# x centred before its deviation is known, and the deviation put into the placed queries: attention and expert FFN on eight cores

## The chip, the cores and the metric

The kernel runs on all eight NeuronCores of one Trainium2 chip (two dies of four cores). Each core computes 128 of the 1,024 rows of the output, with no exchange between cores. The metric is the device time in microseconds of the slowest core; lower is better.

Five engines work side by side, each through its own list of instructions in order: TensorE (PE; its weight loads are PEld), VectorE (DVE), ScalarE (ACT), GpSimd (POOL) and SyncE (SP). They wait for one another by semaphores. Transfers are issued by an engine's queue and land later.

## What is computed

One layer: normalized x attends to a context, the result is added to x, and a mixture-of-experts FFN of the normalized sum is added to that. Cut to what matters:

```python
def _layernorm(x, axis=-1, eps=1e-05):
    m = jnp.mean(x, axis=axis, keepdims=True)
    v = jnp.var(x, axis=axis, keepdims=True)
    return (x - m) / jnp.sqrt(v + eps)

# _L0_xattn_ref: 16 heads of 8, query = _layernorm(x), key = value = ctx
        Q = split_heads(query @ w_q.T)
        K = split_heads(key @ w_k.T)
        V = split_heads(value @ w_v.T)
        scores = jnp.einsum('bhqd,bhkd->bhqk', Q, K) / jnp.sqrt(jnp.asarray(D_K, dtype=Q.dtype))
        scores = jnp.where(mask[:, None, :, :] == 0, -1000000000.0, scores)
        attn = jax.nn.softmax(scores, axis=-1)
        out = jnp.einsum('bhqk,bhkd->bhqd', attn, V)
        out = out.transpose(0, 2, 1, 3).reshape(b, s, D_MODEL)
        return out @ w_o.T + b_o
...
    x = x + _L0_xattn_ref(_layernorm(x, axis=-1), ctx_1024, ctx_1024, mask_BxSxS2_ik0, ...)
    x = x + _L0_ffn_ref(_layernorm(x, axis=-1), ...)
    return x
```

x is (4, 256, 128), ctx (4, 256, 128), the mask (4, 256, 256) of int32. The FFN has 32 experts of hidden width 64, of which 8 are taken, and a shared one of 128; its code is not touched.

## The kernel before

Each core takes one batch's half: 128 query rows, 256 keys, all 16 heads. All is in SBUF at once, and nothing is tiled over time but the heads: eight units `u` of two heads each, in two batches of four units. The order of every engine's work is the order of its code block; semaphores are set by hand.

**Transfers.** SP's queue issues, in this order, x (L214), qpack (L215: identity, the 0/1 placing columns, W_q), mask (L216), vpack (L217: W_v, W_o, the router's weights), rows (L218: the bias b_o and the router's bias, spread over the partitions) and the three FFN weights. ScalarE's queue issues kpack (L454: the context turned, W_k).

**Start.** VectorE takes mean and variance of x (L511, L512), adds eps (L513); GpSimd raises it to -1/2 (L235, `rstd`); VectorE makes `xn` = (x - mean) * rstd (L515). TensorE runs keep-awake products (L327) of constants, nine of them, then the K product (L332), four more keep-awake products, turns `xn` (L336), and multiplies W_q by it (L338). In between VectorE copies the turned xn with the factor 1/sqrt(8), `QSCALE` (L537). GpSimd makes the bf16 `bias` of the mask: -2^100 where it is 0 (L238).

**Placed queries.** The Q product's result is in `q_place` (PSUM). A head has only 8 of the 128 rows, so four heads of a 32-row group share it: VectorE multiplies it by 0/1 columns into `q_placed`, 128 x 4 x 128, two quarters in each of two instructions (L522). Scores of unit `u`, head `i` are then a product of 32 rows of `q_placed` with `kT` (L275), added in PSUM to the bias, which a product of `identb` with `bias` puts there first (L262, one for each unit). The first four units' biases stand ahead of the first eight score products.

**Attention.** VectorE takes the row maxima of a unit's scores (L528, `minus_top`), ScalarE the exponentials with their sums (L466, sixteen), TensorE turns them (L289), VectorE or ScalarE copies them out (L534, L472), TensorE sums the values (L316). `v_place` is spread into `v_wide` by VectorE (L549).

**Output product.** `xb` = x + b_o is made by GpSimd (L243). To have the second norm's centred input without a detour, the kernel also needs `xb_centred` and `wo_centred`, xb and W_o less their row means. VectorE takes those means (L578, L579, L582, L584) between its copies, GpSimd subtracts them (L246, L249). TensorE uses them at L381 and L385. The FFN follows.

## Time and profile before

| | us |
|---|---|
| median of 3 runs | 39.38 (39.18 to 39.40) |
| the profiled execution | 39.21 |
| its span, slowest core (core 6) | 37.3 |
| its span, fastest core (core 7) | 36.2 |

| engine, core 6 | busy us | share of the span | instructions |
|---|---|---|---|
| PE | 33.2 | 89% | 273 |
| PEld | 23.9 | 64% | 273 |
| DVE | 22.1 | 59% | 70 |
| ACT | 16.1 | 43% | 50 |
| POOL | 6.4 | 17% | 15 |

A busy share is a mean over parts with different limits, and TensorE's holds the keep-awake products, which compute nothing. What a part waits for is read from the chain of waits and the timeline. The clock that the throttle granted is 1.000 on all cores in this profile.

### The profile page before, as it was taken

Reading aid. Unit: us, or ns where it says so; the run is one execution under the profiler, and the core shown is the slowest. Engines: PE = TensorE matmul, PEld = TensorE weight load, DVE = VectorE, ACT = ScalarE, POOL = GpSimd, SP = SyncE. Lnnn points to the kernel's source line nnn. Section 1 sums busy time; section 2 is a strip of 40 time slices with the busy share of each in tenths; the row PEclk is TensorE's granted clock in tenths of the full one; section 3 lists DMA queues with packets and bytes.
Section 4 is the critical chain, followed back from the end, with each engine's and each line's share of the span. In section 5 each row is a group of like instructions: output and inputs, shape, how many; then the busy total and the mean of one; then the engine's idle time right before and its main releaser. Section 6 shows DMA issues by size and latency. Waiting matters only on the chain.

```text
span 37.3 us, 746 instructions; the slowest of 8 cores (36.2 to 37.3 us)
## 1 busy us (share of the span) xinstructions
PE 33.2 (89%) x273; PEld 23.9 (64%) x273; DVE 22.1 (59%) x70; ACT 16.1 (43%) x50; POOL 6.4 (17%) x15
## 2 busy tenths in 40 slices
PE   1999999959999999999999969999999979999500
PEld 1333152244667557896659749999999959999300
DVE  0006230038099999999997352488885789796300
ACT  0780004000019999999990031795406594000000
POOL 4900504700040000000191006000000019100000
PEclk9999999999999999999999999999999999999999
DMA  0087878878979999998620000001000000000011
GB/s 0 13 263 243 69 123 63 57 79 234 301 289 308 364 308 308 308 345 364 261 83 28 0 0 0 0 0 26 0 0 0 0 0 0 0 0 0 0 40 31
DMA packets 1443, 4.21 MB, mean 113 GB/s; under 512 B 160, under 2 KB 1056, under 8 KB 1056
## 3 DMA queue, kind: packets, MB, share of 16 engines
q1 hardware_dynamic: 1296, 3.97, 39.2%
q10 hardware_dynamic: 144, 0.20, 1.6%
q8 instruction: 2, 0.03, 0.3%
q14 instruction: 1, 0.01, 0.1%
HBM read 4.10 MB, written 0.07 MB: 112 GB/s over the span
## 4 chain that ended last, share of the span: by engine, by line
PE 65%; DVE 24%; ACT 2%; issue 2%
PE s_ps L327 14%; DVE minus_top L528 12%; PE o_ps L428 10%; PE s_ps L410 10%; PE t_ps L402 10%; DVE probT L534 6%; PE o_ps L316 4%; PE t_ps L332 3%; PE s_ps L275 3%; PE s_ps L262 2%; ACT gate L497 2%; PE t_ps L338 1%; PE s_ps L378 1%; PE t_ps L393 1%; DVE v_wide L549 1%
## 5 line engine op out<-in xcount | busy, mean ns | idle before, releaser
L466 ACT ACTIVATE prob<-s_ps,minus_top 128x256 f32<-128x256 f32 x14 | 6.5, 506 | 4.7 <-DVE minus_top L528 4.7
L327 PE MATMUL s_ps<-const-bfloat16-1.0 128*32 128x512 bf16 x13 | 5.4, 582 | 0.8 <-PEq L710 0.8
L528 DVE TENSOR_REDUCE minus_top<-s_ps 128x2 f32<-128x512 f32 x7 | 4.4, 681 | 1.2 <-PE s_ps L275 1.2
L402 PE MATMUL t_ps<-x2T,wg_sb 128*128 128x128 f32 x34 | 4.5, 278 | 0.2 <-ACT gate L497 0.2
L402 PEld LDWEIGHTS t_ps<-x2T,wg_sb 128*128 128x128 f32 x34 | 4.1, 192 | 0.4 <-ACT gate L497 0.4
L327 PEld LDWEIGHTS s_ps<-const-bfloat16-1.0 128*32 128x32 bf16 x13 | 1.6, 133 | 3.8 <-issue 3.8
L428 PE MATMUL o_ps<-wd_sb,hid 128*128 128x128 f32 x34 | 4.0, 276 | 0.0
L410 PE MATMUL s_ps<-x1cT,wu_sb 128*128 128x128 f32 x32 | 3.9, 278 | 0.0
L428 PEld LDWEIGHTS o_ps<-wd_sb,hid 128*128 128x128 f32 x34 | 3.9, 192 | 0.0
L497 ACT ACTIVATE gate<-t_ps 128x512 f32<-128x512 f32 (+2 forms) x6 | 2.7, 472 | 2.6 <-PE t_ps L402 2.6
L410 PEld LDWEIGHTS s_ps<-x1cT,wu_sb 128*128 128x128 f32 x32 | 3.7, 192 | 0.0
L275 PE MATMUL s_ps<-kT,q_placed 32*128 32x256 f32 x28 | 3.4, 401 | 0.0
L466 ACT ACTIVATION_READ_ACCUMULATOR prob<-s_ps,minus_top 128x1 f32 x14 | 3.4, 240 | 0.0
L608 DVE TENSOR_TENSOR hid<-gw_sb,s_ps 128x512 f32<-128x512 f32 (+1 forms) x5 | 2.8, 580 | 0.4 <-POOL gw_sb L257 0.3
L275 PEld LDWEIGHTS s_ps<-kT,q_placed 32*128 32x128 f32 x28 | 2.1, 184 | 1.3 <-issue 1.2
L289 PE MATMUL t_ps<-q_in,prob 128*128 128x128 f32 x16 | 2.6, 285 | 0.0
L616 DVE TENSOR_TENSOR gw_sb<-s_ps,gate 128x512 f32<-128x512 f32 (+1 forms) x4 | 2.2, 554 | 0.6 <-ACT gate L497 0.6
L257 POOL TENSOR_TENSOR gw_sb<-gate,up_sb 128x512 f32<-128x512 f32 x1 | 1.3, 1276 | 7.4 <-ACT gate L497 7.4
L289 PE MATMUL s_ps<-q_in,prob 128*128 128x128 f32 x16 | 2.4, 280 | 0.0
L289 PEld LDWEIGHTS t_ps<-q_in,prob 128*128 128x128 f32 x16 | 1.7, 140 | 1.0 <-DVE v_wide L549 0.4
L316 PE MATMUL o_ps<-probT,v_wide 128*32 128x128 f32 x64 | 2.3, 277 | 0.0
L262 PE MATMUL s_ps<-bias,identb 128*128 128x512 bf16 x7 | 2.2, 379 | 0.0
(106 smaller groups left out, 44.2 us busy)
## 6 DMA issues: line engine op xcount, KB each, us to landing
wg_sb<-in_wgT SPq DMA_DIRECT2D x1, 1088.0 KB, 11.5
wu_sb<-in_wuT SPq DMA_DIRECT2D x1, 1088.0 KB, 14.4
wd_sb<-in_wdT SPq DMA_DIRECT2D x1, 1088.0 KB, 16.5
k_in<-in_kpack ACTq DMA_DIRECT2D x1, 192.0 KB, 2.7
v_in<-in_vpack SPq DMA_DIRECT2D x1, 144.0 KB, 5.1
q_in<-in_qpack SPq DMA_DIRECT2D x1, 130.0 KB, 2.6
mask_sb<-in_mask SPq DMA_DIRECT2D x1, 128.0 KB, 4.5
row_sb<-in_rows SPq DMA_DIRECT2D x1, 80.0 KB, 7.9
```

Source lines behind the costliest of these rows:

```text
L262: nc.tensor.matmul(place, identb[:, :], bias[:, :].unsqueeze(1).broadcast_to([P, heads, S]), start=True, stop=False, skip_group_check=True)
L275: last = nc.tensor.matmul(s_place(BATCH * b + j, i), q_placed[rows_of, UH * b + i, :], kT[rows_of, :], start=False, stop=True, skip_group_ ...
L289: last = nc.tensor.transpose(t_place(u, i)[:, c, :], prob[:, u, i, c * P:(c + 1) * P], ident)
L316: last = nc.tensor.matmul(o_ps[ROWS * r:ROWS * (r + 1), 0:P], v_wide[:, c, slot * P + ROWS * r:slot * P + ROWS * (r + 1)], probT[:, u, c, ...
L327: nc.tensor.matmul(bank[0:ROWS, :], ones[:, 0:ROWS], ones, start=True, stop=True, skip_group_check=True)
L402: last = nc.tensor.matmul(g_place(k)[:, i * P:(i + 1) * P], wg_sb[:, (first + i) * P:(first + i + 1) * P], x2T[:, :], start=True, stop=True)
L410: last = nc.tensor.matmul(u_place(k)[:, i * P:(i + 1) * P], wu_sb[:, (first + i) * P:(first + i + 1) * P], (x1cT if k else x2T)[:, :], sta ...
L428: last = nc.tensor.matmul(o_ps[:, 0:D], hid[:, k, i * P:(i + 1) * P], wd_sb[:, first + i, :], start=(k == 0), stop=(k == NFG - 1 and i == ...
L466: nc.scalar.activation(prob[:, u, i, :], s_place(u, i), ACT.Exp, bias=minus_top[:, h:h + 1], accum_out=z[:, r, slot:slot + 1]).then_inc(p_ ...
L497: nc.scalar.activation(gate[:, k, 0:count * P], g_place(k), ACT.Silu).then_inc(gate_ready, 1)
L528: nc.vector.tensor_reduce(minus_top[:, UH * u:UH * (u + 1)], s_bank(u).rearrange("q (i k) -> q i k", k=S), AX.X, ALU.max, negate=True).the ...
L608: nc.vector.tensor_tensor(hid[:, k, 0:count * P].rearrange("f (i t) -> f i t", t=P), gw_sb[:, k, 0:count * P].rearrange("f (i t) -> f i t" ...
```

## The change

**Transfers.** x is the only transfer of the first slot; kpack, now with W_q and the placing columns (322 KB), comes second on SP's queue and mask third, then the FFN weights. vpack and rows go to ScalarE's queue, behind its table load. qpack is gone: GpSimd makes the identity twice (f32 and bf16) with affine selects over a tile of ones.

**Norm of x.** VectorE makes `xc` = x - mean, and only then adds eps to the variance. TensorE turns `xc`. `rstd` is turned apart: a transpose of rstd spread over 128 columns gives `rstdT`, whose column q holds query q's value in every row. ScalarE copies both out. `q_placed` = q_place * placing column (which now holds 1/sqrt(8)) * rstdT, in four instructions, one for each quarter.

**Bias.** VectorE makes it of the mask, ahead of the placings. Unit 0's bias product stays ahead of the scores; for units 1, 2 and 3 the scores open the group and the bias is added behind them (`BIAS_LATER`).

**Keep-awake products.** Seven instead of nine, and none behind K's.

**Means of xb and W_o.** GpSimd halves both rows by adding, 64, 32, ... 1, and multiplies by 1/128; then it centres both. VectorE's four statistics operations are gone.

```diff
-WARM, FILL_COUNT = 9, 4
+WARM = 7
+BIAS_LATER = (1, 2, 3)
...
             sp.dma_start(x_sb[:, :], x).then_inc(d_x, 16)
-            sp.dma_start(q_in[:, :], qpack).then_inc(d_q, 16)
+            sp.dma_start(k_in[:, :], kpack).then_inc(d_k, 16)
             sp.dma_start(mask_sb[:, :], mask).then_inc(d_mask, 16)
-            sp.dma_start(v_in[:, :], vpack).then_inc(d_v, 16)
-            sp.dma_start(row_sb[:, :], rows.partition_broadcast(P)).then_inc(d_rows, 16)
...
+            nc.gpsimd.memset(all_ones[:, :], 1.0).then_inc(ones_set, 1)
             nc.gpsimd.memset(minus_half[:, :], -0.5)
+            pool.wait_ge(ones_set, 1)
+            nc.gpsimd.affine_select(out=ident, in_=all_ones[:, :], pattern=[[-1, P]], compare_op=ALU.is_equal, fill=0.0,
+                                    base=0, channel_multiplier=1).then_inc(ident_set, 1)
+            nc.gpsimd.affine_select(out=identb[:, :], in_=all_ones[:, :], pattern=[[-1, P]], compare_op=ALU.is_equal, fill=0.0,
+                                    base=0, channel_multiplier=1).then_inc(ident_set, 1)
             nc.gpsimd.memset(v_wide[:, :, :], 0.0)
...
-            pool.wait_ge(d_mask, 16)
-            nc.gpsimd.tensor_scalar(bias[:, :], mask_sb[:, :], 0.0, MASKED, ALU.is_equal,
-                                    ALU.mult).then_inc(bias_ready, 1)
...
+            half = D // 2
+            pool.wait_ge(d_v, 16)
+            nc.gpsimd.tensor_tensor(halves[:, 1, :], wo[:, 0:half], wo[:, half:D], ALU.add).then_inc(halved, 1)
             pool.wait_ge(d_x, 16)
             pool.wait_ge(d_rows, 16)
             nc.gpsimd.tensor_tensor(xb[:, :], x_sb[:, :], bo_rows, ALU.add).then_inc(xb_ready, 1)
...
+            while half > 1:
+                half //= 2
+                pool.wait_ge(halved, steps)
+                nc.gpsimd.tensor_tensor(halves[:, :, 0:half], halves[:, :, 0:half], halves[:, :, half:2 * half],
+                                        ALU.add).then_inc(halved, 1)
+                steps += 1
+            pool.wait_ge(halved, steps)
+            nc.gpsimd.tensor_scalar(means[:, :], halves[:, :, 0], 1.0 / D, None, ALU.mult).then_inc(means_ready, 1)
...
                     for j in groups:
                         rows_of = slice(ROWS * j, ROWS * (j + 1))
                         last = nc.tensor.matmul(s_place(BATCH * b + j, i), q_placed[rows_of, UH * b + i, :], kT[rows_of, :],
-                                                start=False, stop=True, skip_group_check=True)
-                        if i == UH - 1:
+                                                start=(i == 0 and BATCH * b + j in BIAS_LATER),
+                                                stop=(BATCH * b + j not in BIAS_LATER), skip_group_check=True)
+                        if i == UH - 1 and BATCH * b + j not in BIAS_LATER:
                             last.then_inc(s_ready[j], 1)
...
-            act.dma_start(k_in[:, :], kpack).then_inc(d_k, 16)
 
             nc.scalar.activation(tiny[:, :], ones[:, 0:1], ACT.Exp)
-
+            act.dma_start(v_in[:, :], vpack).then_inc(d_v, 16)
+            act.dma_start(row_sb[:, :], rows.partition_broadcast(P)).then_inc(d_rows, 16)
+
+            act.wait_ge(xcT_ps, 1)
+            nc.scalar.activation(xcT[:, :], xcT_place, ACT.Copy).then_inc(xcT_ready, 1)
+            act.wait_ge(rstdT_ps, 1)
+            nc.scalar.activation(rstdT[:, :], rstdT_place, ACT.Copy).then_inc(rstdT_ready, 1)
             act.wait_ge(k_ps, 1)
...
+            def place_queries(t):
+                nc.vector.scalar_tensor_tensor(out=q_placed[:, t, :], in0=q_place, scalar=place_rows[:, t:t + 1], in1=rstdT[:, :],
+                                               op0=ALU.mult, op1=ALU.mult).then_inc(q_placed_ready, 1)
```

TensorE from its first product to the value product, before. Names: `s_ps`, `t_ps`, `o_ps` are PSUM banks, `q_in` holds the identity and W_q, `k_in` the context and W_k.

```order
L327 MATMUL s_ps<-const-bfloat16-1.0 32x512 x9
L332 MATMUL t_ps<-k_in 128x256 [waits loaded_k]
L327 MATMUL s_ps<-const-bfloat16-1.0 32x512 x4
L336 MATMUL t_ps<-q_in,xn 128x128 [waits xn_ready,loaded_q]
L338 MATMUL t_ps<-xnT,q_in 128x128 [waits xnT_ready]
L262 MATMUL s_ps<-bias,identb 128x512 [waits bias_ready,identb_ready]
L262 MATMUL s_ps<-bias,identb 128x512 x3
L275 MATMUL s_ps<-kT,q_placed 128x256 [waits q_placed_ready,kT_ready]
L275 MATMUL s_ps<-kT,q_placed 128x256 x7
L349 MATMUL t_ps<-v_in,k_in 128x128 [waits q_placed_ready,loaded_v]
```

And in the changed kernel, where `k_in` holds W_q as well:

```order
L340 MATMUL s_ps<-const-bfloat16-1.0 32x512 x7
L346 MATMUL t_ps<-ident,xc 128x128 [waits xc_ready,ident_set]
L348 MATMUL t_ps<-k_in 128x256 [waits loaded_k]
L350 MATMUL o_ps<-ident,rstd 128x128 [waits rstd_ready]
L352 MATMUL t_ps<-xcT,k_in 128x128 [waits xcT_ready]
L277 MATMUL s_ps<-bias,identb 128x512 [waits bias_ready]
L287 MATMUL s_ps<-kT,q_placed 128x256 [waits q_placed_ready,kT_ready]
L287 MATMUL s_ps<-kT,q_placed 128x256 x3
L287 MATMUL s_ps<-kT,q_placed 128x256 [waits q_placed_ready]
L287 MATMUL s_ps<-kT,q_placed 128x256 x3
L277 MATMUL s_ps<-bias,identb 128x512 x3
L363 MATMUL t_ps<-v_in,k_in 128x128 [waits q_placed_ready,loaded_v]
```

K's product is no longer between two rows of keep-awake products; the turn of x stands ahead of it, that of rstd behind it, and the scores wait for each pair of placings apart.

VectorE from its first operation to the first row maximum, before:

```order
L511 BN_STATS stats<-x_sb 128x6 [waits loaded_x]
L512 BN_AGGR mean_var<-stats 128x2 [waits dve_step]
L513 TENSOR_SCALAR vareps<-mean_var 128x1 [waits dve_step]
L515 TENSOR_SCALAR xn<-x_sb,mean_var,rstd 128x128 [waits rstd_ready]
L518 CAST identb<-q_in 128x128 [waits loaded_q]
L537 TENSOR_SCALAR xnT<-t_ps 128x128 [waits xnT_ps]
L522 TENSOR_TENSOR q_placed<-t_ps,q_in 128x256 [waits q_ps]
L522 TENSOR_TENSOR q_placed<-t_ps,q_in 128x256
L528 TENSOR_REDUCE minus_top<-s_ps 128x2 [waits s_ready_of_row_group_0]
```

and in the changed kernel:

```order
L530 BN_STATS stats<-x_sb 128x6 [waits loaded_x]
L531 BN_AGGR mean_var<-stats 128x2 [waits dve_step]
L532 TENSOR_SCALAR xc<-x_sb,mean_var 128x128 [waits dve_step]
L533 TENSOR_SCALAR vareps<-mean_var 128x1
L535 TENSOR_SCALAR bias<-mask_sb 128x256 [waits loaded_mask]
L538 SCALAR_TENSOR_TENSOR q_placed<-t_ps,k_in,rstdT 128x128 [waits q_ps,rstdT_ready]
L538 SCALAR_TENSOR_TENSOR q_placed<-t_ps,k_in,rstdT 128x128 x3
L543 TENSOR_REDUCE minus_top<-s_ps 128x2 [waits s_ready_of_row_group_0]
```

The wait for the mask has come to VectorE, ahead of the placings; the copy of the turned x has left it.

GpSimd at its start, before:

```order
L228 MEMSET minus_half 128x1
L229 MEMSET v_wide 128x1088
L230 MEMSET gscore 128x6
L231 MEMSET gtake 128x6
L235 ISA
L235 TENSOR_TENSOR rstd<-vareps,minus_half 128x1 [waits var_ready,pool_set]
```

and in the changed kernel, where an instruction without a name of its own (ISA) stands ahead of the selects:

```order
L229 MEMSET all_ones 128x128
L230 MEMSET minus_half 128x1
L232 ISA
L232 AFFINE_SELECT ident<-all_ones 128x128 [waits ones_set]
L234 AFFINE_SELECT identb<-all_ones 128x128
L236 MEMSET v_wide 128x1088
L237 MEMSET gscore 128x6
L238 MEMSET gtake 128x6
L242 TENSOR_TENSOR rstd<-vareps,minus_half 128x1 [waits var_ready,pool_set]
```

v_wide's memset and the power now stand behind two selects.

## Rows read from the trace of the kernel before

**Rows 1.** the page's head

```profile
span 37.3 us, 746 instructions; the slowest of 8 cores (36.2 to 37.3 us)
```

**Rows 2.** chain that ended last, core 6: start us, us, what

```profile
0.76 4.00 PE s_ps L327 x9
4.76 1.15 PE t_ps L332 x2
...
8.36 0.86 PE s_ps L262 x4
...
10.31 0.16 DVE minus_top L528
```

**Rows 3.** timeline of core 6, 0 to 10 us: start us, us, engine, line, operation

```profile
1.14 0.43 SPq L215 DMA_DIRECT2D q_in<-in_qpack  x1
...
1.15 1.28 ACT L456 ACT_TABLE_LOAD   x1 [1.15 <-PEq L710]
...
3.04 0.29 DVE L511 BATCH_NORM_STATS2 stats<-x_sb 128x6 f32<-128x128 f32 x1 [3.04 <-DMA x_sb<-in_x]
...
3.58 0.15 DVE L513 TENSOR_SCALAR vareps<-mean_var 128x1 f32<-128x1 f32 x1
...
3.89 0.55 POOL L235 TENSOR_TENSOR rstd<-vareps,minus_half 128x1 f32<-128x1 f32 x1 [2.06 <-DVE vareps L513]
...
4.47 0.35 DVE L515 TENSOR_SCALAR xn<-x_sb,mean_var,rstd 128x128 f32<-128x128 f32 x1 [0.73 <-POOL rstd L235]
...
6.15 1.09 POOL L238 TENSOR_SCALAR bias<-mask_sb 128x256 bf16<-128x256 int32 x1 [1.72 <-DMA mask_sb<-in_mask]
...
7.16 0.33 PE L336 MATMUL t_ps<-q_in,xn 128*128 128x128 f32 x1
...
7.87 0.49 PE L338 MATMUL t_ps<-xnT,q_in 128*128 128x128 f32 x2 [0.38 <-DVE xnT L537]
...
9.15 1.15 PE L275 MATMUL s_ps<-kT,q_placed 32*128 32x256 f32 x16
```

**Rows 4.** timeline of core 6, attention, 11 to 22 us

```profile
11.04 0.47 ACT L466 ACTIVATE prob<-s_ps,minus_top 128x256 f32<-128x256 f32 x1 [4.70 <-DVE minus_top L528]
...
17.79 0.56 ACT L466 ACTIVATE prob<-s_ps,minus_top 128x256 f32<-128x256 f32 x1
...
21.19 0.39 PE L381 MATMUL t_ps<-q_in,xb_centred 128*128 128x128 f32 x2
```

**Rows 5.** timelines: core 7's first maximum; core 3's chain and first maximum

```profile
9.14 0.69 DVE L528 TENSOR_REDUCE minus_top<-s_ps 128x2 f32<-128x512 f32 x1 [1.16 <-PE s_ps L275]
...
1.61 5.05 DMA mask_sb<-in_mask
...
10.10 0.69 DVE L528 TENSOR_REDUCE minus_top<-s_ps 128x2 f32<-128x512 f32 x1 [1.99 <-PE s_ps L275]
```

**Rows 6.** groups by line and form, core 6: busy us, mean ns | idle before

```profile
L592 DVE TENSOR_TENSOR oT<-o_ps,zT 128x128 f32<-128x128 f32 x1 | 0.3, 291 | 0.8 <-PE o_ps L316 0.8
...
L243 POOL TENSOR_TENSOR xb<-x_sb,row_sb 128x128 f32<-128x128 f32 x1 | 0.5, 452 | 3.3 <-DMA row_sb<-in_rows 3.3
```

**Rows 7.** DMA issues: KB each, us to landing; q_in, v_in core 6; then 4; 7

```profile
v_in<-in_vpack SPq DMA_DIRECT2D x1, 144.0 KB, 5.1
q_in<-in_qpack SPq DMA_DIRECT2D x1, 130.0 KB, 2.6
...
row_sb<-in_rows SPq DMA_DIRECT2D x1, 80.0 KB, 8.8
...
mask_sb<-in_mask SPq DMA_DIRECT2D x1, 128.0 KB, 3.5
```

**Rows 8.** L327 after 4.7 us, core 6, then core 1: ns min/median/max, starts

```profile
L327 PE MATMUL s_ps<-const-bfloat16-1.0 x5: 378/543/635, 4.1 to 6.8; 128*32 128x512 bf16 x5
...
L327 PE MATMUL s_ps<-const-bfloat16-1.0 x4: 378/380/389, 5.0 to 5.7; 128*32 128x512 bf16 x4
```

**Rows 9.** busy time by stretch, core 6 (PE, PEld, DVE, ACT, POOL, clock, DMA)

```profile
9.20:13.90 4.70, 4.69 (x41) 2.96 (x40) 3.59 (x8) 2.86 (x13) 0.45 (x1) 1.00 0.98 317
```

More of the change, by code:

```diff
@@ L62, in head_at, with build @@
     return GH * (u % BATCH) + UH * (u // BATCH) + i
-def build(nc, x, kpack, qpack, vpack, rows, mask, wgT, wuT, wdT, out):
+def build(nc, x, kpack, vpack, rows, mask, wgT, wuT, wdT, out):
     with ExitStack() as ctx:
@@ L109, in build @@
         zT, oT = sb("zT", [P, P]), sb("oT", [P, P])
-        xb_stats, xb_mean_var, xb_centred = sb("xb_stats", [P, 6]), sb("xb_mean_var", [P, 2]), sb("xb_centred", [P, D])
-        wo_stats, wo_mean_var, wo_centred = sb("wo_stats", [P, 6]), sb("wo_mean_var", [P, 2]), sb("wo_centred", [P, D])
+        halves, means = sb("halves", [P, 2, D // 2]), sb("means", [P, 2])
+        xb_centred, wo_centred = sb("xb_centred", [P, D]), sb("wo_centred", [P, D])
         x1, x1cT = sb("x1", [P, D]), sb("x1cT", [P, P])
@@ L705 @@
             "x": a["x"][b, q],
[L706 removed]
+            "kpack": np.concatenate([a["ctx_1024"][b].T, a["L0_xattn_w_k"].T, a["L0_xattn_w_q"].T, places], 1),
             "mask": a["mask_BxSxS2_ik0"][b, q],
```

107 lines of the change are left out of this document (46 added, 61 removed).

## The prediction

> **What bounds the kernel now.** I read the head of the page first, for the frame: the profiled execution took 39.21 us, its slowest core, core 6, has a span of 37.3 us, the fastest 36.2 [rows 1]; 1.91 us lie around the span. Then the chain of waits of core 6 [rows 2]. The reader should see in it that up to 10.31 us it is nearly all TensorE: nine keep-awake products, the K product, more keep-awake products, the turn of xn, the Q product, four bias products, the first scores. At 10.31 VectorE's first row maximum starts, and the attention proper with it.
>
> The timeline tells what those pieces wait for. The variance of x is known at 3.58, GpSimd's power runs from 3.89 to 4.44, xn is ready at about 4.8, but TensorE turns it only at 7.16, because K and the keep-awake products stand ahead of it. The mask is there at about 6.1, and GpSimd takes 1.09 us to make the bias of it [rows 3].
>
> The attention part is paced by ScalarE: its sixteen exponentials start at 11.04, the last at 17.79 [rows 4], so (17.79 - 11.04) / 15 = 0.45 us apart, with no hole. What starts the first maximum earlier therefore moves all that follows, one for one. The cores bear it out: on core 7 the first maximum starts at 9.14, which is 1.17 before core 6's 10.31, and the spans are 36.2 and 37.3, 1.1 apart [rows 1, 2, 5].
>
> Not every core is bound alike. On core 3 the mask, issued at 1.61, lands 5.05 later, at 6.66, and stands in the chain; its first maximum starts at 10.10 [rows 5]. So two paths count: TensorE's queue (core 6) and the mask (core 3).
>
> **Core 6, part by part.** The statistics of x start at 3.04, the mean is there at 3.58, and the centring, with the 0.35 us of the like-sized xn, ends at 3.93 [rows 3]. Seven keep-awake products instead of nine, 0.43 apart (nine in 4.00 us with the tail of the last [rows 2]), free TensorE at 0.76 + 7 x 0.43 = 3.77. The turn of x starts at 3.97. A turn took 0.33 at 7.16 [rows 3]; here TensorE may be at its lower level, so 0.33 to 0.66, and I take 0.5. ScalarE copies it in 0.29 (the nearest row is VectorE's product of this size from PSUM [rows 6]), beside the K product. That keeps the 1.15 of the chain's piece [rows 2]: 4.3 to 5.45. K's data now come in one piece of 322 KB, second on SP's queue; with x these are 386 KB, as many as x, k and q were on two queues, and q, issued at 1.14 in that place, landed after 2.6, at 3.7 [rows 3, 7]. So no wait.
>
> The power starts up to 0.35 later than before, since vareps now stands behind the centring: 4.24 to 4.79, with its 0.55 [rows 3]. K hides that until 5.45. Then the turn of rstd, 5.45 to 5.95, its copy by ScalarE to 6.25, and the Q product behind the turn, 0.49 at 7.87 [rows 3] and up to 0.98 at half the rate: 5.8 to 6.8. K's copy is queued behind the other two and ends by 6.7: hidden. The bias is made by VectorE once the mask is in: 6.13 plus 0.35 (as xn) to 0.55 is 6.5 to 6.7: hidden by the Q product as well. The price of one placing of 128 columns lies between 0.29 [rows 6] and 0.35 [rows 3]; I take 0.3, as it has the first row's shape. First score: 6.8 + 0.3 + 0.05 = 7.15. From first score to first maximum it was 10.31 - 9.15 = 1.16 [rows 2, 3], and the eight score products of that stretch stay. First maximum at 8.3: a gain of 2.0. Three of the four bias products of the chain's 0.86 [rows 2] now come behind the scores, hidden by the first maximum; uncovered they would cost 0.64.
>
> **TensorE's level** takes part of this back. On core 6 the nine keep-awake products of 512 columns ran 0.43 apart, 1.2 GHz; four bias products of that width took 0.86 at 8.36 [rows 2], 2.4 GHz. Of core 6's keep-awake products after 4.1 us the longest took 635 ns and the shortest, at the end, 378; on core 1, from 5.0 on, all took 378 to 389 [rows 8]. The rise thus came near 6.6 on the one and before 5.0 on the other, each time behind an unbroken row of wide products. The change takes six of the thirteen out and leaves short products and waits. If a core is still at 1.2 GHz during the scores, the 1.16 from first score to first maximum at most doubles; part of it is latency, so I take 0.9. First maximum 9.2, gain 1.1.
>
> The Trainium skill (TensorE: Matmul & The Clock Gate, Part 1) says that the throttled level is the default and that sustained activity releases it. By that the gain is nearer 1.1 than 2.0 wherever the keep-awake row was needed; the trace agrees as far as it goes, 635 ns first and 378 ns later.
>
> **Core 3.** From its mask: 6.75 + 0.35 (bias) + 0.04 + 0.3 (placing) + 0.05 + 1.16 = 8.65 against 10.10, a gain of 1.45. The landing is kept in this sum: x, k and mask are the first three of SP's queue, with as many bytes ahead as before, while v and rows run beside them on ScalarE's queue instead of behind. Bounds for the landing: 3.5 (core 7 [rows 7]) to 5.05 us after the issue.
>
> **The rest.** GpSimd makes ones and two identities before v_wide. No row shows an affine select; nearest are the 0.45 of a 128x128 add [rows 6] and the 1.09 of the bias [rows 3]. With 0.1 for a small memset and 1.0 for v_wide GpSimd is free at 0.72 + 0.2 + 2 x 0.45 + 1.2 = 3.0, at worst 4.3, so the power is at most 0.06 late. Ahead of the selects stands an instruction with no row, which stood in front of the power before; it is bounded by 0 and the 2.06 of idle time there [rows 3]. I take it as short; at 2.06 the power ends at 5.65, 0.2 past K's cover.
>
> The means by halves start when rows has landed: 8.8 after its issue on the worst core [rows 7], and the issue now stands behind ScalarE's table load, whose end was 2.43 [rows 3], with an activation and v's issue: 3.1 + 8.8 = 11.9. Then ten operations of at most 0.45 (as xb [rows 6]), two of which, the centrings, may reach 1.09: 11.9 + 8 x 0.45 + 0.45 + 2 x 1.09 = 18.1. TensorE wants xb_centred at 21.19 - 2.0 = 19.2 [rows 4]. Hidden by 1 us or more; without that cover each late microsecond costs one. v, landing 5.1 after an issue at 2.65 [rows 7], is in at 7.8, before the scores are through at 8.0 or later.
>
> The Trainium skill (GPSIMD Engine Reference, Engine selection) sends a reduction along the free dimension to VectorE, GpSimd being about half as fast with two inputs. The rows differ less, 0.45 against 0.29 [rows 6], and by either nothing is lost here, since the work has no one waiting.
>
> VectorE loses four statistics operations between its copies, but the sums end with ScalarE's last exponential, 17.79 + 0.56 [rows 4]: worth nothing. The weights are issued two places earlier, and the chain has no transfer of them: nothing.
>
> **Sum.** The slowest core decides, and each core has its own rise. Core 6's kind gives 1.1 to 2.0, core 3's 1.45. I expect at least one core of the first kind at the low end: 39.21 - 1.2 = 38.0, and the median shown, 39.38, is 0.17 above the profiled time, so 38.0 to 38.2. I say **38.1**, with a range of its own from 37.6 to 38.6.
>
> **Rivals.**
> *More is won.* TensorE rises in time on all cores, and x and the mask land earlier, x having no partner in flight. With core 7's 3.5 core 3 gains 1.5 more, TensorE's path binds at 2.0 to 2.2, and the time is 37.2. For it: such a landing exists. Against: the missing keep-awake products. 0.18.
> *The mask comes later still.* v and rows now compete with it, and VectorE waits for it ahead of all placings, so every score stands behind. One microsecond past 6.66 gives 10.10 - 9.65 = 0.45: 38.9. 0.12.
> *GpSimd is late at the start.* Selects and the instruction ahead of them take 2.4 us more than I count: rstd at 5.95, 0.5 past K's cover, and on a core whose level is low as well the gain is 0.6: 38.8. 0.10.
> *Slower: TensorE stays at 1.2 GHz.* From 9.20 to 13.90 it was busy 4.69 us [rows 9]. All of it at half rate adds 4.7 at most; less the front's 2.0 that is +2.7, and half of that, +1.3, for what ScalarE's pace absorbs: 40.7. It decides where 2.0 us of full-rate work run at half rate, that is with a rise later than 4 us behind the first score, past 11.2. Against: TensorE is dense from there on. 0.07.
> The likeliest has 0.53.
>
> A measurement of this kernel can tell about 1%, 0.4 us, from no change. Faster by more than that: 0.53 + 0.18 and some half of the two middling rivals, 0.83; within 1%: 0.10; slower: 0.07. The range goes from the first rival past the second: 37.2 to 39.1.
>
> **What would show it.** Right: a first maximum at 8.3 to 9.2 on the slowest core, exponentials 0.45 apart behind it, xb_centred done by 18.1, and scores that take about 1 us longer on a core whose bias products take over 600 ns. Wrong: a hole in ScalarE's exponentials (TensorE too slow), placings held by the mask past 7.5, a turn of rstd that waits for GpSimd, or xb_centred holding TensorE before the last attention products.

## The result: 43.5 us, slower by a tenth

The changed kernel takes 43.5 us in the median of four runs (43.19 to 43.91), the kernel before 39.34 beside it: a ratio of 1.101, with a 95% interval of 1.094 to 1.108. The forecast was 38.1 us with a range of 37.2 to 39.1. The sign was wrong. Some executions are marked slow, because one die is over 1% longer at a lower granted clock or the whole is over 1.5% above the kernel's fastest, and the ratio and all times from here on use the others alone: for the changed kernel 43.19 and 43.36, or 43.3.

The profiled execution took 43.19 us; its slowest core is core 0. The head of its page, the engines and the DMA issues (KB each, us from issue to landing):

```profile
span 41.4 us, 748 instructions; the slowest of 8 cores (37.6 to 41.4 us)
...
PE 33.3 (81%) x268; PEld 25.1 (61%) x268; DVE 22.0 (53%) x67; ACT 16.9 (41%) x52; POOL 8.3 (20%) x26
...
k_in<-in_kpack SPq DMA_DIRECT2D x1, 258.0 KB, 6.3
v_in<-in_vpack ACTq DMA_DIRECT2D x1, 144.0 KB, 2.3
mask_sb<-in_mask SPq DMA_DIRECT2D x1, 128.0 KB, 8.3
row_sb<-in_rows ACTq DMA_DIRECT2D x1, 80.0 KB, 8.5
```

The part after the span is as before: 43.19 - 41.4 = 1.8 against 1.91. All the loss is in the span, 41.4 against the 37.3 of [rows 1]. TensorE is busy as long as before (33.3 us, with five products fewer), in a longer span: it waits, and some of its products run slower. Against [rows 7] two transfers stand out. K's data took 6.3 us from issue to landing, where q in that place took 2.6, and the mask 8.3, where it took 3.5 to 5.1 over the cores. v, on its new queue, took 2.3 instead of 5.1.

The chain that ended last of core 0, start us, us, what:

```profile
1.68 8.26 DMA mask_sb<-in_mask
...
9.96 0.51 DVE bias L535
...
10.52 0.61 PE s_ps L277
11.12 2.02 PE s_ps L287 x16
13.14 1.39 PE s_ps L277 x3
```

In [rows 2] the chain was TensorE's own work up to 10.31. Here it is the mask from 1.68 to 9.94, and then scores at half the pace: 2.02 for the sixteen, where core 6 of the kernel before had the row of 1.15 in [rows 3].

The timeline of core 0, start us, us, engine, line, operation; it answers to [rows 3, 4, 5]:

```profile
0.79 1.28 ACT L469 ACT_TABLE_LOAD   x1 [0.79 <-PEq L716]
...
0.85 0.38 ACTq L470 DMA_DIRECT2D v_in<-in_vpack  x1
...
1.07 0.29 POOL L232 TENSOR_SCALAR_AFFINE_SELECT ident<-all_ones 128x128 f32<-128x128 f32 x1
1.21 0.43 SPq L218 DMA_DIRECT2D k_in<-in_kpack  x1
...
1.26 0.46 ACTq L471 DMA_DIRECT2D row_sb<-in_rows  x1
...
3.78 0.56 POOL L242 TENSOR_TENSOR rstd<-vareps,minus_half 128x1 f32<-128x1 f32 x1 [1.13 <-DVE vareps L533]
...
3.91 0.47 PE L346 MATMUL t_ps<-ident,xc 128*128 128x128 f32 x1
...
7.51 1.22 PE L348 MATMUL t_ps<-k_in 128*128 128x256 f32 x2 [3.13 <-DMA k_in<-in_kpack]
...
9.86 0.45 POOL L249 TENSOR_TENSOR xb<-x_sb,row_sb 128x128 f32<-128x128 f32 x1 [5.24 <-DMA row_sb<-in_rows]
9.96 0.50 DVE L535 TENSOR_SCALAR bias<-mask_sb 128x256 bf16<-128x256 int32 x1 [6.34 <-DMA mask_sb<-in_mask]
10.38 1.11 DVE L538 SCALAR_TENSOR_TENSOR q_placed<-t_ps,k_in,rstdT 128x128 f32<-128x128 f32 x4
...
11.05 2.09 PE L287 MATMUL s_ps<-kT,q_placed 32*128 32x256 f32 x16
...
13.16 2.48 DVE L543 TENSOR_REDUCE minus_top<-s_ps 128x2 f32<-128x512 f32 x4 [1.67 <-PE s_ps L287]
...
13.89 0.47 ACT L485 ACTIVATE prob<-s_ps,minus_top 128x256 f32<-128x256 f32 x1 [4.36 <-DVE minus_top L543]
...
17.27 0.69 DVE L543 TENSOR_REDUCE minus_top<-s_ps 128x2 f32<-128x512 f32 x1 [1.23 <-PE s_ps L287]
...
18.00 0.48 ACT L485 ACTIVATE prob<-s_ps,minus_top 128x256 f32<-128x256 f32 x1 [0.35 <-DVE minus_top L543]
...
22.48 0.25 DVE L577 RECIPROCAL zinv<-z 128x16 f32<-128x16 f32 x1 [0.21 <-ACT prob L485]
```

Read from the top: v is issued at 0.85, before k (1.21), and rows at 1.26, right behind it. The norm of x goes as it was meant to, and the turn of x is at 3.91. Then TensorE has nothing until K's data, at 7.51. The mask lets the bias start at 9.96, the first maximum comes at 13.16 instead of 10.31 (2.85 later), and VectorE's reciprocal of the exponentials' sums at 22.48 instead of the 18.47 of core 6 before. So 1.2 us more were lost between those two. They begin at the fifth maximum, at 17.27, which waited 1.23 us for TensorE: ScalarE, which had started at 13.89, had its ninth exponential at 18.00 instead of 13.89 + 8 x 0.45 = 17.49. It sat idle 0.35 us in front of that one, 0.17 in front of the eleventh and 0.30 in front of the thirteenth, each time for VectorE's maximum. Only the first of these maxima had waited for TensorE; the two others stood right behind VectorE's copies, which had been pushed back with it. From the reciprocal to the end it is 18.9 us, before 18.8. First maximum 2.85 and attention 1.2 are the 4.1 us of the span. Not every core shows the second part: core 3, whose first maximum is the latest (13.98), has its reciprocal at 22.15, 8.17 us later, as core 6 had before (8.16).

TensorE's level, 1.2 or 2.4 GHz, is read here from the durations. The granted clock of the profile says 0.50 on core 3 while its sixteen scores take 2.06 us, but 1.00 on core 0, where they take 2.09. The 1.000 of the kernel before does not show the low level of its first nine keep-awake products (4.00 us in [rows 2]) either. From 11 to 13 us, core 0, then core 3 (busy us of PE, PEld, DVE, ACT, POOL, then clock, DMA share, GB/s):

```profile
11.00:13.00 2.00, 2.00 (x17) 1.22 (x16) 0.49 (x2) 0.00 (x0) 1.45 (x7) 1.00 1.00 326
11.00:13.00 2.00, 1.80 (x15) 1.05 (x17) 1.13 (x4) 0.45 (x2) 1.42 (x8) 0.50 0.94 313
```

### The profile page after: what moved, and what is told of

The parts are those of the page before. It is cut to its first block, busy times and chain, and to the rows that moved or that the text cites. A ratio compares the mean times of both kernels' runs of the same rounds, so it can differ in the third digit from the quotient of the medians.

```text
span 41.4 us, 748 instructions; the slowest of 8 cores (37.6 to 41.4 us)
## 1 busy us (share of the span) xinstructions
PE 33.3 (81%) x268; PEld 25.1 (61%) x268; DVE 22.0 (53%) x67; ACT 16.9 (41%) x52; POOL 8.3 (20%) x26
## 4 chain that ended last, share of the span: by engine, by line
PE 67%; DMA 20%; ACT 2%; DVE 2%; SPq 2%; issue 1%
DMA mask_sb<-in_mask 20%; PE s_ps L287 10%; PE o_ps L442 9%; PE s_ps L424 9%; PE t_ps L416 9%; PE s_ps L277 7%; PE o_ps L329 5%; PE t_ps L302 5%; PE s_ps L302 5%; PE t_ps L363 2%; ACT gate L516 1%; DVE bias L535 1%; SPq L218 1%; PE s_ps L392 1%; PE t_ps L407 1%
## 5 line engine op out<-in xcount | busy, mean ns | idle before, releaser
L277 PE MATMUL s_ps<-bias,identb 128*128 128x512 bf16 x7 | 3.5, 553 | 1.1 <-DVE bias L535 1.1
L287 PE MATMUL s_ps<-kT,q_placed 32*128 32x256 f32 x28 | 4.3, 554 | 0.0
L535 DVE TENSOR_SCALAR bias<-mask_sb 128x256 bf16<-128x256 int32 x1 | 0.5, 497 | 6.3 <-DMA mask_sb<-in_mask 6.3
L340 PE MATMUL s_ps<-const-bfloat16-1.0 128*32 128x512 bf16 x7 | 3.1, 625 | 0.8 <-PEq L716 0.8
L348 PE MATMUL t_ps<-k_in 128*128 128x256 f32 x2 | 1.2, 714 | 3.1 <-DMA k_in<-in_kpack 3.1
L287 PEld LDWEIGHTS s_ps<-kT,q_placed 32*128 32x128 f32 x28 | 2.6, 261 | 1.8 <-issue 1.5
L268 POOL TENSOR_TENSOR rstd<-vareps,minus_half 128x1 f32<-128x1 f32 x1 | 0.6, 574 | 12.5 <-DVE vareps L604 12.5
L485 ACT ACTIVATION_READ_ACCUMULATOR prob<-s_ps,minus_top 128x1 f32 x14 | 2.9, 209 | 0.0
L348 PEld LDWEIGHTS t_ps<-k_in 128*128 128x128 f32 x2 | 0.5, 310 | 3.4 <-DMA k_in<-in_kpack 3.4
L302 PE MATMUL t_ps<-ident,prob 128*128 128x128 f32 x16 | 2.5, 280 | 0.0
```

What stands on the lines that cost most here:

```text
L277: return nc.tensor.matmul(place, identb[:, :], bias[:, :].unsqueeze(1).broadcast_to([P, heads, S]), start=not later, stop=later, skip_grou ...
L287: last = nc.tensor.matmul(s_place(BATCH * b + j, i), q_placed[rows_of, UH * b + i, :], kT[rows_of, :], start=(i == 0 and BATCH * b + j in ...
L302: last = nc.tensor.transpose(t_place(u, i)[:, c, :], prob[:, u, i, c * P:(c + 1) * P], ident)
L340: nc.tensor.matmul(bank[0:ROWS, :], ones[:, 0:ROWS], ones, start=True, stop=True, skip_group_check=True)
L485: nc.scalar.activation(prob[:, u, i, :], s_place(u, i), ACT.Exp, bias=minus_top[:, h:h + 1], accum_out=z[:, r, slot:slot + 1]).then_inc(p_ ...
```

## The experiments

The eight cores of one profile differ, so the table gives the least and the most over the cores. Landings are us from the issue, of the profiled execution, which in before_moved, rows_late, awake, rows_spread and before_means is not one of those behind the time (it took 44.89, 42.28, 44.79, 38.77 and 40.51 us); "first max" is the start of VectorE's first row maximum on the earliest and on the latest core; "stretch" is the time from first score to first maximum.

| run | time, us | ratio (95%) | k lands | mask lands | first max | stretch |
|---|---|---|---|---|---|---|
| before | 39.34 | | 2.5-3.4 | 3.5-5.1 | 9.14-10.31 | 1.2 |
| changed | 43.3 | 1.101 (1.094-1.108) | 5.0-8.2 | 5.7-8.7 | 10.52-13.98 | 1.7-2.1 |
| before_moved | 45.18 | 1.151 (1.144-1.158) | 3.6-6.0 | 5.7-8.7 | 11.22-15.98 | 1.2-2.1 |
| rows_distinct | 40.03 | 1.018 (1.012-1.024) | 3.2-5.3 | 4.7-6.1 | 8.74-11.15 | 1.1-2.1 |
| weights_late | 40.05 | | 3.8-5.9 | 4.1-6.0 | 8.37-11.22 | 1.1-2.0 |
| rows_late | 41.47 | | 3.1-4.4 | 4.1-5.4 | 7.91-10.13 | 1.1-2.1 |
| old_order | 38.88 | | 2.7-4.4 | 4.1-5.0 | 7.69-10.15 | 1.1-2.0 |
| awake | 42.78 | | 4.9-8.7 | 5.8-8.8 | 10.66-15.92 | 1.2 |
| order_awake | 38.22 | 0.973 (0.969-0.976) | 2.7-4.9 | 4.3-5.1 | 8.23-9.34 | 1.2 |
| awake_front | 38.05 | 0.971 (0.963-0.978) | 2.7-4.0 | 3.7-4.5 | 8.60-9.54 | 1.1 |
| v_on_scalar | 38.69 | 0.986 (0.982-0.991) | 2.8-4.5 | 4.1-5.6 | 8.63-9.98 | 1.1 |
| rows_spread | 38.63 | 0.982 (0.973-0.990) | 2.7-4.3 | 4.1-4.5 | 8.79-9.86 | 1.1 |
| k_on_scalar | 40.23 | 1.022 (1.017-1.028) | 3.1-3.8 | 3.2-3.6 | 8.85-11.48 | 1.2 |
| before_means | 39.3 | 1.002 (0.995-1.008) | 2.6-3.7 | 3.5-5.1 | 9.28-10.40 | 1.2 |

The times of weights_late, rows_late, old_order and awake rest on one execution each, so they have no interval; the medians of all their executions are 41.17, 42.52, 38.88 and 43.93. rows_distinct and rows_spread rest on two and three. The runs were measured in three sessions, beside the kernel before at 39.22 to 39.28.

### The transfers alone, on the kernel before

```diff
+            sp.dma_start(k_in[:, :], kpack).then_inc(d_k, 16)
             sp.dma_start(q_in[:, :], qpack).then_inc(d_q, 16)
             sp.dma_start(mask_sb[:, :], mask).then_inc(d_mask, 16)
-            sp.dma_start(v_in[:, :], vpack).then_inc(d_v, 16)
-            sp.dma_start(row_sb[:, :], rows.partition_broadcast(P)).then_inc(d_rows, 16)
...
-            act.dma_start(k_in[:, :], kpack).then_inc(d_k, 16)
+            act.dma_start(v_in[:, :], vpack).then_inc(d_v, 16)
+            act.dma_start(row_sb[:, :], rows.partition_broadcast(P)).then_inc(d_rows, 16)
```

> The kernel before with the transfers' move alone: SyncE issues x, k, q, mask and the weights, ScalarE issues v and rows first thing. No computing engine's work is changed. If the move is what costs the changed kernel its time, k, q and mask land late here too, 5 us and more from the issue for q and 6 to 8 for the mask, and the time rises from 39.3 by 2 to 4.5, to 41.5 to 43.5. If the loss came from the arithmetic as it was rearranged, it stays within 0.5 of 39.3.

It rose by 5.9 us, to 45.2, more than the whole change does and more than the expected 41.5 to 43.5. DMA issues of its slowest core, core 3:

```profile
q_in<-in_qpack SPq DMA_DIRECT2D x1, 130.0 KB, 8.2
mask_sb<-in_mask SPq DMA_DIRECT2D x1, 128.0 KB, 8.7
row_sb<-in_rows ACTq DMA_DIRECT2D x1, 80.0 KB, 7.7
```

So the loss is made by the transfers' move, and the rest of the change gives part of it back. No product of TensorE was touched here, and all thirteen keep-awake products are in place; still the stretch grew to between 1.6 and 2.1 us on four of the eight cores. The low level can come from late landings alone.

### What of the move: the broadcast read, the weights behind

One read row, 128 times, or 128 rows once:

```diff
-            act.dma_start(row_sb[:, :], rows.partition_broadcast(P)).then_inc(d_rows, 16)
+            act.dma_start(row_sb[:, :], vpack[:, 0:D + E]).then_inc(d_rows, 16)
```

> The changed kernel, but rows' transfer reads the first 640 bytes of each of the 128 rows of vpack instead of one row of 640 bytes 128 times: as many reads, of the same size, from 128 places. The bias of the output product and the router's bias are then other numbers. If reading one place 128 times on all cores is what slows the transfers beside it, k lands in 3 to 4 us of its issue instead of 5.0 to 8.2, and the time falls to 40 to 41. If any transfer of that size in flight does it, landings and time stay as they are, 43 to 44.

With 128 places to read from, as many bytes in reads of the same size, the changed kernel takes 40.03 us, a ratio of 1.018 instead of 1.101: 8 of 10 points of its loss are gone, 3.3 us. DMA issues of its slowest core, core 2:

```profile
k_in<-in_kpack SPq DMA_DIRECT2D x1, 258.0 KB, 5.3
...
mask_sb<-in_mask SPq DMA_DIRECT2D x1, 128.0 KB, 5.6
row_sb<-in_vpack ACTq DMA_DIRECT2D x1, 80.0 KB, 5.5
```

k fell from 5.0-8.2 to 3.2-5.3 over the cores (3 to 4 had been expected), the mask from 5.7-8.7 to 4.7-6.1. The transfer engines show the difference directly. Core 0 from 5 to 7 us, the changed kernel, then this run; the last two numbers are their busy share and the GB/s moved:

```profile
5.00:7.00 2.00, 0.00 (x0) 0.00 (x0) 0.00 (x0) 0.00 (x0) 0.00 (x0) 1.00 1.09 78
5.00:7.00 2.00, 1.47 (x5) 1.18 (x6) 0.29 (x1) 0.28 (x2) 1.22 (x4) 1.00 1.09 295
```

Equally busy, they move a quarter of the bytes while the one row is read. The four cores whose k lands last in the changed kernel (0, 3, 4, 7) are at 78 to 103 GB/s in these two microseconds, its other four at 208 to 303, and all eight cores of rows_distinct at 216 to 297. Seven of these eight still have a stretch of 1.6 to 2.1, so TensorE's level has a part in the loss that is left. The numbers that these rows hold are not those of the reference; the instructions are the same. The 128 places lie in vpack, which v's transfer reads beside it, so what other 128 places would cost was not tried.

The three weight transfers held until the mask has landed:

```diff
             sp.dma_start(mask_sb[:, :], mask).then_inc(d_mask, 16)
+            sp.wait_ge(d_mask, 16)
             sp.dma_start(wg_sb[:, :], wgT).then_inc(d_wg, 16)
```

> The changed kernel with one edit: SyncE waits for the mask's landing before it issues the three FFN weights. Theory A (rows) expects k and mask to land as late as before the edit, within 0.5 us, and a time of 43.5 or a little more. Theory B (the weights) expects k within 3 us of its issue, mask within 4.5, and 39.5 or below; the weights then start at about 5.5 us and end at about 18, in time for their first use.

Neither theory has it alone. k landed after 3.8 to 5.9, so holding the weights back gives 1.2 to 2.3 us at the two ends of the range, and the time is 40.05 in its one execution; but it is still 1.3 to 2.5 above the 2.5 to 3.4 before (192 KB then), with rows beside it. rows itself now takes 4.2 to 6.1, against 5.8 to 8.5 in the changed kernel: the slow reads and the weights slow each other too.

Rows issued only behind the copy of K:

```diff
-            act.dma_start(row_sb[:, :], rows.partition_broadcast(P)).then_inc(d_rows, 16)
...
             nc.scalar.activation(kT[:, :], k_place, ACT.Copy).then_inc(kT_ready, 1)
+            act.dma_start(row_sb[:, :], rows.partition_broadcast(P)).then_inc(d_rows, 16)
```

> The changed kernel with one edit: ScalarE's queue issues rows only behind its copy of K, instead of right behind v at 1.26 us. In the changed kernel K's data landed 6.3 us after their issue (core 0) and the mask 8.3. Theory A (the 128 reads of one row of 640 bytes, in flight beside k and mask, hold them up): k lands within 3 us of its issue, mask within 4.5, and the time falls from 43.5 to 39.5 or below. Theory B (the three large weight transfers, now issued two places earlier, at 2.15 instead of 3.06, take the engines from k and mask): landings stay at 5 to 8 us and the time stays within 0.5 of 43.5. If both act, k lands near 4.5 and the time is about 41.5.

The landings came near what theory A has, k after 3.1 to 4.4 (not within 3) and the mask after 4.1 to 5.4 (not within 4.5), and the first maxima at 7.91 to 10.13. The time, 41.47, did not, since rows, among the weights, took 8.9 to 12.0 us and became the bound itself. Core 7's timeline, where it landed last:

```profile
17.44 0.46 POOL L249 TENSOR_TENSOR xb<-x_sb,row_sb 128x128 f32<-128x128 f32 x1 [12.29 <-DMA row_sb<-in_rows]
...
20.25 0.25 POOL L260 TENSOR_SCALAR means<-halves 128x2 f32<-128x2 f32 x1
20.59 0.61 POOL L262 TENSOR_SCALAR xb_centred<-xb,means 128x128 f32<-128x128 f32 x1
...
21.26 0.73 PE L395 MATMUL t_ps<-ident,xb_centred 128*128 128x128 f32 x2 [2.29 <-POOL xb_centred L262]
```

xb is made at 17.44, the means 2.8 us later, and TensorE waits 2.3 us for xb_centred. This is the chain of halves with its cover gone, at its measured length: from xb's start to xb_centred's end 3.8 us.

### v and rows back behind the mask

```diff
             sp.dma_start(mask_sb[:, :], mask).then_inc(d_mask, 16)
+            sp.dma_start(v_in[:, :], vpack).then_inc(d_v, 16)
+            sp.dma_start(row_sb[:, :], rows.partition_broadcast(P)).then_inc(d_rows, 16)
...
-            act.dma_start(v_in[:, :], vpack).then_inc(d_v, 16)
-            act.dma_start(row_sb[:, :], rows.partition_broadcast(P)).then_inc(d_rows, 16)
```

> The changed kernel with v and rows moved back to SyncE's queue behind the mask, so that ScalarE's queue issues nothing at the start. Theory A (rows in flight early) expects most of the loss to go, since the first rows read then starts a microsecond later and behind the mask: k within 3 us of its issue, mask within 5, time 38.5 to 40. Theory C (a third possibility: whatever stands third in the row of transfers is held by something that is bound to the time since the start, as v was in the kernel before, from 3.7 to 5.5 us) expects k to land in about 3 us but the mask in 5 or more, and 39.5 to 40.5. Theory B expects k late as it is, as the weights are issued at 3.1: less late than now, 41 to 42.

38.88 us: all of the loss is gone and 0.4 more. k lands in 2.7 to 4.4. That is not within theory A's 3 on every core, though rows (issued at 2.6) and the weights (from 3.1) now stand behind it in its own queue; why k takes 4.4 us on some cores stays open. The cores now fall into two kinds. First bias product on cores 0 and 1, timelines, start us, us:

```profile
7.36 0.63 PE L279 MATMUL s_ps<-bias,identb 128*128 128x512 bf16 x1
8.18 1.95 PE L289 MATMUL s_ps<-kT,q_placed 32*128 32x256 f32 x16 [0.19 <-DVE q_placed L538]
...
6.36 0.39 PE L279 MATMUL s_ps<-bias,identb 128*128 128x512 bf16 x1 [1.08 <-DVE bias L535]
6.71 1.15 PE L289 MATMUL s_ps<-kT,q_placed 32*128 32x256 f32 x16
```

Core 0, with 0.63 and scores over 1.95 us, has its first maximum at 10.15; core 1, with 0.39 and 1.15, at 7.84. The same products take 1.6 and 1.7 times as long: that is the level of TensorE, low on cores 0, 2 and 7.

### TensorE's level

The changed kernel with its transfers as they are, and sixteen keep-awake products more:

```diff
+            keep_awake(8, m_ps)
             pe.wait_ge(d_k, 16)
             nc.tensor.matmul(k_place, wk, ctxT, start=True, stop=True).then_inc(k_ps, 1)
...
+            keep_awake(8, m_ps)
             pe.wait_ge(bias_ready, 1)
             masked(0)
```

> The changed kernel with eight keep-awake products between the turn of x and K's product, and eight more between the Q product and the first bias product; transfers as in the changed kernel. If TensorE's low level costs what the second half of the loss looks like (scores 2.0 us instead of 1.1, bias products 610 ns instead of 379, on the slowest cores), the first maximum comes about 1.2 us behind the first score instead of 2.0 and the time falls by 1.0 to 1.5, to 42.0 to 42.5. If transfers alone decide, nothing moves by more than 0.3.

The stretch from first score to first maximum fell to 1.2 us on every core, from up to 2.1, and the first bias product took 0.39 on all. The time, 42.78 in its one execution, is only some 0.5 lower, not the 1.0 to 1.5 expected. k landed as late as 8.7 us here, and the products themselves can stand in the way. On core 4, the slowest of the profile, the eight behind the Q product came at the low level:

```profile
11.71 2.79 PE L340 MATMUL s_ps<-const-bfloat16-1.0 128*32 128x512 bf16 x8
```

The bias product followed only at 14.43, while VectorE's placings had begun at 11.90. Fewer of them, with v and rows behind the mask, make the cleaner pair:

```diff
-WARM = 7
+WARM = 8
...
+            keep_awake(3, m_ps)
             pe.wait_ge(d_k, 16)
...
+            keep_awake(3, m_ps)
             pe.wait_ge(bias_ready, 1)
```

> The kernel of the run old_order (v and rows on SyncE's queue behind the mask) with keep-awake products put back: eight instead of seven at the start, three between the turn of x and K's product, three between the Q product and the first bias product. In old_order (38.88 us) the slowest cores 0, 2 and 7 ran their first bias products in over 600 ns and their scores in 1.8 to 2.0 us, the others in about 390 ns and 1.15 us. If TensorE's lower level there is for want of wide products, all cores now show the first bias product near 380 ns, the slowest first maximum falls from 10.15 to about 9.3, and the time to 38.1 to 38.5. If the late landing of k on those cores (4.4 us) is the whole cause, the time stays at 38.7 to 39.0. A cost of their own is 3 x 0.21 us on cores where K is early; these are not the slowest.

38.22 against old_order's 38.88, with the first maximum at 9.34 on the latest core instead of 10.15: the low level costs the slowest core 0.8 us, and the kernel some 0.7. A late k by itself is not what makes the scores slow: on core 7 it landed after 4.9 us, later than on any core of old_order, and the stretch was 1.2. This version is 2.7% faster than the kernel before. Its slowest core, 7, chain of waits:

```profile
1.21 4.88 DMA k_in<-in_kpack
...
6.13 0.70 PE t_ps L351 x2
...
7.17 0.75 PE s_ps L342 x3
...
8.24 1.08 PE s_ps L289 x16
```

The Trainium skill (TensorE: Matmul & The Clock Gate, Part 1) says that the throttled level is the default and that activity releases it. These runs agree: 0.63 us for the bias product on cores 0, 2 and 7 of old_order, 0.39 on all cores of order_awake.

Moving the keep-awake products ahead (six before K, one before the bias):

```diff
-            keep_awake(3, m_ps)
+            keep_awake(6, m_ps)
             pe.wait_ge(d_k, 16)
...
-            keep_awake(3, m_ps)
+            keep_awake(1, m_ps)
             pe.wait_ge(bias_ready, 1)
```

> As order_awake (38.27 us), with the keep-awake products moved ahead: six between the turn of x and K's product, one between the Q product and the first bias product. In order_awake the three behind the Q product stood in the chain of waits of core 7 (7.17 to 7.92), where the placings and the bias would have let the scores start about 0.4 us earlier. Expected: first bias product still near 380 ns on all cores, slowest first maximum at 8.9 instead of 9.34, time 37.8 to 38.2. If the low level comes back on a core whose k is late, that core's first maximum is at 9.8 or later and the time 38.5 to 39.

38.05: no different from 38.22, as the intervals overlap. What was won behind the Q product was lost ahead of K: on core 4 K's data landed 3.2 us after 1.21, at 4.4, but its product starts at 6.75, behind the six.

### The other placements

k back on ScalarE's queue, from order_awake:

```diff
             sp.dma_start(x_sb[:, :], x).then_inc(d_x, 16)
-            sp.dma_start(k_in[:, :], kpack).then_inc(d_k, 16)
...
+            act.dma_start(k_in[:, :], kpack).then_inc(d_k, 16)
             nc.scalar.activation(tiny[:, :], ones[:, 0:1], ACT.Exp)
```

> The kernel of the run order_awake with k's transfer alone moved back to ScalarE's queue, issued at 0.72 as in the kernel before; x, mask, v, rows stay on SyncE's. k (258 KB) then starts 0.45 us earlier and beside x. Expected: k lands at 3.9 to 4.4 us from the start instead of 4.0 to 5.7; x lands 0.3 to 0.7 later; the mask, now second on its queue, at 5 to 5.5. Time 37.8 to 38.4, 0 to 0.5 below order_awake. If x's landing decides instead, it is as slow as order_awake or slower.

40.2 us, 2.0 slower, where 0 to 0.5 less had been expected. The mask was early (3.2 to 3.6) and k as forecast, but x landed after 2.9 to 3.6 instead of 1.8 to 2.2. The chain of its slowest core, 7:

```profile
0.79 3.57 DMA x_sb<-in_x
...
5.82 1.39 PE s_ps L341 x3
7.21 1.15 PE t_ps L350 x2
...
9.00 1.07 PE s_ps L341 x3
```

But x's lateness alone is not worth 2.0 us. On core 4 x landed at the same 4.38, and its timeline goes on faster:

```profile
4.38 0.29 DVE L533 BATCH_NORM_STATS2 stats<-x_sb 128x6 f32<-128x128 f32 x1 [4.38 <-DMA x_sb<-in_x]
...
5.59 0.82 PE L341 MATMUL s_ps<-const-bfloat16-1.0 128*32 128x512 bf16 x3
6.34 0.70 PE L350 MATMUL t_ps<-k_in 128*128 128x256 f32 x2
```

Its first maximum is at 9.55, 0.2 behind the latest of order_awake; core 7's is at 11.48. The 1.9 us between the two cores are TensorE's level: core 7 took 1.39 us for the three keep-awake products and 1.15 for K's product, and for the next three keep-awake products 1.07. In each of the four executions one to three cores have a span of 38.3 to 38.7 us and the others 35.9 to 36.9, so this was no single accident. The turn of x now comes at 4.7 to 5.4, after 0.3 to 1.0 us in which TensorE had nothing to do. That this gap is what leaves a core at the low level is argued, not shown, since core 4 had the same gap and rose. "x alone first" is thus worth some 0.2 us by itself, and more where the level hangs on it.

v alone on ScalarE's queue, from awake_front:

```diff
             sp.dma_start(mask_sb[:, :], mask).then_inc(d_mask, 16)
-            sp.dma_start(v_in[:, :], vpack).then_inc(d_v, 16)
             sp.dma_start(row_sb[:, :], rows.partition_broadcast(P)).then_inc(d_rows, 16)
...
             nc.scalar.activation(tiny[:, :], ones[:, 0:1], ACT.Exp)
+            act.dma_start(v_in[:, :], vpack).then_inc(d_v, 16)
```

> As awake_front, with v alone issued by ScalarE's queue at the start, rows behind the mask on SyncE's. In the changed kernel v and rows went there together. If rows alone is the harm, k lands 3 to 4.9 us after its issue, as in order_awake, and the time is within 0.4 of awake_front's. If v beside k takes its share of the engines as its bytes suggest (144 KB beside 258), k lands about 1 us later and the time is 0.5 to 1.0 above.

38.69, 0.6 slower than awake_front, with intervals that do not overlap. k's landing (2.8 to 4.5) moved by half a microsecond at most, not by the one expected for v's share; x's moved to 2.2 to 3.5 from 1.8 to 2.2, and the mask's to at most 5.6 from 4.5. So v on the second queue is not free either.

rows as 128 equal rows, from awake_front:

```diff
-            sp.dma_start(row_sb[:, :], rows.partition_broadcast(P)).then_inc(d_rows, 16)
+            sp.dma_start(row_sb[:, :], rows).then_inc(d_rows, 16)
...
-        "rows": np.concatenate([a["L0_xattn_b_o"], a["L0_ffn_gate_bias"]]),
+        "rows": np.tile(np.concatenate([a["L0_xattn_b_o"], a["L0_ffn_gate_bias"]]), (P, 1)),
```

> As awake_front, with rows given as 128 equal rows of 640 bytes, each read once, instead of one read 128 times; order of transfers unchanged (behind v). If the slow reads hold up only what is in flight beside them, k and mask (ahead) land as in awake_front and rows itself lands in 5 us instead of 5.3 to 8.1; the time is within 0.3, as nothing waits for rows. If other cores' reads of rows slow a core's k and mask, those land up to 1 us earlier and the time falls to 37.3 to 37.6.

rows itself now lands after 4.2 to 5.1 us instead of 5.4 to 8.2; what is ahead of it does not gain, and neither does the time (38.63, above awake_front's 38.05, with intervals that overlap).

### The means by halves, alone

Made on the kernel before: VectorE's four statistics operations taken out, GpSimd's block of halves put in.

```diff
-            dve.wait_ge(xb_ready, 1)
-            nc.vector.bn_stats(xb_stats[:, :], xb[:, :]).then_inc(xb_stats_ready, 1)
-            nc.vector.bn_stats(wo_stats[:, :], wo).then_inc(wo_stats_ready, 1)
             turned_copy(3)
-            dve.wait_ge(xb_stats_ready, 1)
-            nc.vector.bn_aggr(xb_mean_var[:, :], xb_stats[:, :]).then_inc(xb_mean_ready, 1)
-            dve.wait_ge(wo_stats_ready, 1)
-            nc.vector.bn_aggr(wo_mean_var[:, :], wo_stats[:, :]).then_inc(wo_mean_ready, 1)
```

> The kernel before with one part of the change alone: the means of xb and W_o made by GpSimd by adding halves, VectorE's four statistics operations gone. The prediction priced this at nothing, since the sums end with ScalarE's last exponential: 39.1 to 39.4, within 0.3% of the kernel before. The rival, that VectorE's 0.55 us between its copies are on the path, gives 38.7 to 38.8. A loss, from GpSimd's operations beside VectorE's, would show as row maxima longer than 690 ns.

A ratio of 1.002 (0.995 to 1.008): nothing, as priced. Core 0's timeline:

```profile
12.25 0.68 DVE L540 TENSOR_REDUCE minus_top<-s_ps 128x2 f32<-128x512 f32 x1
...
17.62 0.25 DVE L575 RECIPROCAL zinv<-z 128x16 f32<-128x16 f32 x1 [0.50 <-ACT prob L478]
```

VectorE now stands idle 0.50 us in front of the reciprocal, waiting for ScalarE; the row maxima are 0.68 as before.

## Why the prediction was wrong, step by step

**v's and rows' issue, wrong.** "the issue now stands behind ScalarE's table load" was read from the order of the list. The trace has v's issue at 0.85 and rows' at 1.26, while the table load runs from 0.79. The price of rows' late landing was worked out with care from 3.1; it lands at 9.8 instead of 11.9, as it starts earlier, and it starts right beside K's data.

**K's data, wrong, and the step that turned the sign.** "So no wait" compared bytes and places on queues: q landed at 3.7, so k should. (The bytes had a slip too: k is 258 KB, 322 is x and k together, so even fewer stood ahead than before.) It landed at 7.5 on core 0. What counted was what is in flight beside and behind it: one row read 128 times (3.3 us of the time by rows_distinct, with the transfer engines at 78 GB/s on core 0 instead of 295) and the large weights a microsecond earlier (weights_late). The hint was in the trace: rows took 5.4 to 8.8 us before for 80 KB, the worst per byte of all, and the prediction used this row for rows' own landing alone. The Trainium skill (DMA: Bandwidth & Descriptors, Queues, rings and completion order) says that each DMA engine takes turns between the queues that have work; by that a second queue is no way around the first. v_on_scalar agrees, where v alone on it made x land after up to 3.5 us instead of 2.2, and so does before_moved, with the mask after up to 8.7 us.

**The mask, wrong by the same cause.** "The landing is kept in this sum" (6.66 on core 3) against 9.94 on core 0. The rival "The mask comes later still" had the mechanism, with one microsecond and a chance of 0.12; it was 3.3. The prediction bounded the landing by the rows of the trace before, 3.5 to 5.05, although the change altered what those rows had been measured among. The bounds of a transfer hold only as long as its neighbours stay.

**From mask to first maximum, mechanism right, size off.** Forecast 1.9 at full rate; measured 13.16 - 9.96 = 3.2 on core 0. The bias took 0.50 instead of 0.35. The level added 0.95 (the stretch was 13.16 - 11.05 = 2.11 against 1.16), for which the prediction had 0.9. The remaining 0.2 is unit 0's bias product, 0.61 us at the low level, ahead of the scores where the sum had a placing of 0.3.

**One for one, wrong here.** Behind the first maximum core 0 lost 1.2 us more, the hole in ScalarE's exponentials that the text names as a sign; core 3 lost nothing there. It was in the rival "TensorE stays at 1.2 GHz" with 0.07; the three bias products behind the scores, at 13.14, still took 1.39 us in the chain, where four took 0.86 in [rows 2]. TensorE had nothing to do from 4.4 to 7.5, since K's data came late, and before_moved shows the low level with the late landings alone. The prediction looked for its cause in the keep-awake products taken out and the short products left, and had no late data in it.

**Slips in the sum, without weight here.** A turn of 0.5 from 3.97 ends at 4.47, while the sum starts K's product at 4.3; and the total takes off 1.2, where the low end of the gain was 1.1.

**Right.** xc and the deviation: rstd from 3.78 to 4.34, forecast 4.24 to 4.79, hidden behind K (whose late data would have hidden a later one too). GpSimd's selects: 0.29 each, forecast 0.45, and nothing for the instruction ahead of them. The placings: four in 1.11, so about 0.28 each, forecast 0.3. The means by halves hidden, and the four statistics operations worth nothing (before_means).

**Near by luck.** With the transfers put right and the level kept, the time is 38.22 or 38.05, near the 38.1 of the forecast, but not by its sum. At the full level the sum had the first maximum at 8.3, a gain of 2.0; order_awake has it at 8.23 on its earliest core and at 9.34 on its latest, a gain of 1.0, since K's data landed at 6.1 there, with keep-awake products before and behind K's. The forecast gave back to a low level what the repaired kernel gives back to a late K.
